# Starting the first row maxima of attention before batch 1's q, k and v products are finished

## The diff under test

Batch 0 is made as before. Of batch 1, only the two products of unit 2 (c = 0) are made before the maxima; TensorE then waits for unit 0's stacks and starts the maxima. The four calls for the products with c = 1 stand behind maxima 2 to 5, and the four quarters of v behind maxima 7 to 10. VectorE's two low parts stand behind maxima 5 and 8, its two halves of v behind 11 and 14. Batch 1's v goes to banks 3 and 4 in place of 0 and 1. ScalarE no longer waits for batch 0's v before it copies batch 1's transposed rows. For units 0 to 2 the two loads into the spare row are left out, and the first maximum of a unit waits for the twelve large loads alone.

```diff
@@ -893,6 +893,8 @@
                     eng.dma_start(qst[p0:p0 + DH, ubuf(U)].bitcast(F32),
                                   qk_dram[b % 2, c, src].rearrange("(g r d) n -> r d g n", r=2, d=DH)[par]
                                   ).then_inc(s_ld[ubuf(U)], 16)
+            if U < 3:
+                return
             for par in range(2):
                 r = 64 * par + 3 * DH
                 eng.dma_start(qst[r:r + 1, ubuf(U), :, :].bitcast(F32), xs_dram[SPARE:SPARE + 16, 0:P]
@@ -936,7 +938,7 @@
         def pe_max(eng, U, s):
             b, c = divmod(U, 2)
             if s == 0:
-                eng.wait_ge(s_ld[ubuf(U)], LOADS * (U // 3) + LOADS)
+                eng.wait_ge(s_ld[ubuf(U)], LOADS * (U // 3) + LOADS - 16 * 2)
             ring_free(eng, 33 * U + (s if s < 2 else s + 1))
             pair, par, qt = s // 8, s % 2, (s % 8) // 2
             nc.tensor.matmul(ps[:, max_bank(U, s), :], qst[:, ubuf(U), pair, qt * P:(qt + 1) * P],
@@ -1057,7 +1059,7 @@
 
         FIRST_QK = ((2, 3, 4, 5), (3, 4, 5, 7))
         FIRST_T = ((0, 1), (1, 2))
-        FIRST_V = ((7, 0), (0, 1))
+        FIRST_V = ((7, 0), (3, 4))
 
         def sp_first(eng):
             sp_parts(eng, 0, 0)
@@ -1067,6 +1069,10 @@
             for c in range(2):
                 sp_parts(eng, 1, c)
             sp_stack(eng, 1, 0)
+
+        def first_qk(eng, b, c, n, ks=range(DC)):
+            for k in ks:
+                pe_qk(eng, c, n, k, FIRST_QK[b][2 * c + n])
 
         def pe_first(eng):
             for b in range(2):
@@ -1080,26 +1086,30 @@
                     mm.then_inc(npr.tp, 1)
                 eng.wait_ge(npr.ev0, b + 1)
                 eng.wait_ge(npr.ev1, b + 1)
-                for c in range(2):
-                    for n in range(2):
-                        if b and c + n < 2:
-                            eng.wait_ge(s_lo, 2 * c + n + 2)
-                        elif b:
-                            eng.wait_ge(s_vs, 1)
-                        for k in range(DC):
-                            pe_qk(eng, c, n, k, FIRST_QK[b][2 * c + n])
                 if b:
-                    eng.wait_ge(s_vs, 2)
-                for i in range(TPB):
-                    pe_v(eng, i, FIRST_V[b][i // 2])
-
-            eng.wait_ge(s_lo, 8)
-            eng.wait_ge(s_vs, 4)
+                    eng.wait_ge(s_lo, 3)
+                    first_qk(eng, 1, 0, 0)
+                    first_qk(eng, 1, 0, 1)
+                else:
+                    for c in range(2):
+                        for n in range(2):
+                            first_qk(eng, 0, c, n)
+                    for i in range(TPB):
+                        pe_v(eng, i, FIRST_V[0][i // 2])
+            eng.wait_ge(s_lo, 4)
+            eng.wait_ge(s_vs, 2)
+
+        def pe_first_rest(eng, t):
+            if 2 <= t < 6:
+                first_qk(eng, 1, 1, (t - 2) // 2, ((t - 2) % 2,))
+            if t == 7:
+                eng.wait_ge(s_lo, 6)
+                pe_v(eng, 0, FIRST_V[1][0])
+            if t in (8, 9, 10):
+                pe_v(eng, t - 7, FIRST_V[1][(t - 7) // 2])
 
         def act_first(eng):
             for b in range(2):
-                if b:
-                    eng.wait_ge(s_v, 2)
                 for c in range(DC):
                     act_norm_chunk(eng, npr, b, c, FIRST_T[b][c])
                 for c in range(2):
@@ -1114,12 +1124,21 @@
                 eng.wait_ge(s_x1[xbuf(b)], 16)
                 dve_stats(eng, npr, b)
                 dve_rows(eng, npr, b, xn_n, (lambda: eng.wait_ge(npr.tp, 2)) if b else None)
-            for b in range(2):
-                for c in range(2):
-                    for n in range(2):
-                        dve_lo(eng, b, c, n, FIRST_QK[b][2 * c + n])
-                for half in range(2):
-                    dve_v(eng, b, half, FIRST_V[b][half])
+            for c in range(2):
+                for n in range(2):
+                    dve_lo(eng, 0, c, n, FIRST_QK[0][2 * c + n])
+            for half in range(2):
+                dve_v(eng, 0, half, FIRST_V[0][half])
+            for n in range(2):
+                dve_lo(eng, 1, 0, n, FIRST_QK[1][n])
+
+        def dve_first_rest(eng, t):
+            if t in (5, 8):
+                n = (t - 5) // 3
+                dve_lo(eng, 1, 1, n, FIRST_QK[1][2 + n])
+            if t in (11, 14):
+                half = (t - 11) // 3
+                dve_v(eng, 1, half, FIRST_V[1][half])
 
         def pool_first(eng):
             for b in range(2):
@@ -1138,6 +1157,8 @@
                 V, t = divmod(32 * (U + 1) + s + LEAD, 32)
                 if V < NU:
                     pe_max(eng, V, t)
+                if not scored:
+                    pe_first_rest(eng, s + LEAD)
                 if s == 25 and U + 1 < NU:
                     pe_max_row(eng, U + 1)
                 if scored:
@@ -1283,6 +1304,8 @@
                 V, t = divmod(32 * (U + 1) + s + LEAD, 32)
                 if V < NU:
                     dve_max(eng, V, t)
+                if not scored:
+                    dve_first_rest(eng, s + LEAD)
                 if vv is not None:
                     if s == 3:
                         dve_v(eng, vv, 0, A_BANK)
@@ -1693,6 +1716,7 @@
             pe_first(eng)
             for t in range(LEAD):
                 pe_max(eng, 0, t)
+                pe_first_rest(eng, t)
             for U in UNITS:
                 pe_unit(eng, U)
             pe_last(eng)
@@ -1735,6 +1759,7 @@
             dve_first(eng)
             for t in range(LEAD):
                 dve_max(eng, 0, t)
+                dve_first_rest(eng, t)
             for U in UNITS:
                 dve_unit(eng, U)
             e1[3](eng, dve_between)
```

## The program it belongs to

```python
x = x + 0.5 * ffn(layernorm(x), Wg, W1, W2)          # 8 experts, top 2, relu
x = x + attn(layernorm(x), W_qkv, b_qkv, W_out, b_out)
x = x + 0.5 * ffn(layernorm(x), Wg, W1, W2)

def attn(X):                                          # X: 8 x 512 x 256
    qkv = (einsum('bse,ef->bsf', X, W_qkv) + b_qkv).reshape(B, S, 16, 48)
    q, k, v = split(qkv, 3, axis=-1)                  # 16 channels a head
    a = softmax(einsum('bqhd,bkhd->bhqk', q, k) / 4)
    out = einsum('bhqk,bkhd->bqhd', a, v).reshape(B, S, 256)
    return einsum('bse,ef->bsf', out, W_out) + b_out
```

## Where the time went without the edit

| what | value |
|---|---|
| time, median of three runs | 1311.86 us (1309.86 to 1314.45) |
| the profiled execution's own time | 1321.34 us |
| its span | 1319.6 us |
| mean granted TensorE clock of the span | 0.97 |
| TensorE busy (matmuls) | 1155.7 us, 88% |
| VectorE busy | 770.5 us, 58% |
| one row maximum on VectorE (L967), mean over the kernel | 684 ns |
| the first 20 maxima of unit 0, from 430.33 us | 12.15 us |
| one low part on VectorE (L865) / one half of v (L871), in the ramp | 0.75 / 0.69 us |
| negated maxima row of unit 0 made (L955) | 450.21 us |
| exponentials begin (L985) | 456.62 us |

### One profiled run, no edit

How to read it: one execution, slowest core, us unless ns; L and a number is a source line. 1 busy time by engine, 2 the same in 40 slices (tenths; PEclk the granted TensorE clock), 3 DMA queues, 4 the chain that set the end, 5 groups by cost and what they waited for, 6 DMA issues and landing times.

```text
span 1319.6 us, 26653 instructions
## 1 busy us (share of the span) xinstructions
PE 1155.7 (88%) x7418; PEld 875.9 (66%) x7419; DVE 770.5 (58%) x2245; ACT 531.1 (40%) x1011; POOL 413.3 (31%) x326
## 2 busy tenths in 40 slices
PE   5550999999957899999999999999998998999994
PEld 4440999999954445555554555545453898999984
DVE  6773344444424976777778777777763465344332
ACT  2110222222232176565656566665666322222220
POOL 3786444444441000030301103030203245434334
PEclk9999999999988699999999999999998999899998
DMA  7746999998855845344544544344423788988774
GB/s 251 225 146 249 239 229 227 225 232 222 215 114 123 161 68 112 67 118 66 123 87 88 133 81 123 68 128 72 82 79 103 216 212 216 242 226 218 196 188 76
DMA packets 139206, 206.03 MB, mean 156 GB/s; under 512 B 18416, under 2 KB 77296, under 8 KB 138480
## 3 DMA queue, kind: packets, MB, share of 16 engines
q1 hardware_dynamic: 105552, 158.29, 46.3%
q0 software_dynamic: 27168, 36.19, 14.8%
q10 hardware_dynamic: 6400, 10.51, 2.7%
HBM read 139.01 MB, written 67.80 MB: 157 GB/s over the span
## 4 chain that ended last, share of the span: by engine, by line
PE 39%; DMA 27%; issue 11%; DVE 10%; POOL 6%; ACT 5%; POOLq 2%; ACTq 1%; DVEq 0%; SPq 0%
DMA x_after_ffn<-attn,tidx 14%; DMA out<-vs,tidx 11%; PE ps L978 7%; PE ps L998 7%; PE ps L942 7%; PE ps L843 5%; DVE mx L967 4%; POOL xs_lists L491 4%; PE ps L688 3%; ACT probs L985 2%; PE ps L1044 2%; PE ps L850 2%; PE ps L700 2%; PE ps L390 2%; POOLq L776 2%
## 5 line engine op out<-in xcount | busy, mean ns | idle before, releaser
L967 DVE TENSOR_REDUCE mx<-ps 128x1 f32<-128x512 f32 x512 | 333.0, 684 | 130.6 <-PE ps L942 128.9
L985 ACT ACTIVATE probs<-ps 128x512 f32<-128x512 f32 x512 | 293.5, 602 | 209.3 <-PE ps L978 202.2
L942 PE MATMUL ps<-kst,qst 128*128 128x512 f32 x512 | 254.6, 507 | 9.5 <-DVE mx L967 6.1
L978 PE MATMUL ps<-qst,kst 128*128 128x512 f32 x512 | 216.7, 426 | 8.2 <-ACT probs L985 6.3
L731 DVE SCALAR_TENSOR_TENSOR hidT_l<-ps,hidT_h 128x512 fp32r<-128x512 f32 x142 | 98.2, 692 | 163.7 <-ACT hidT_h L722 160.6
L700 PE MATMUL ps<-w2h,hidT_h 128*128 x568 | 172.5, 304 | 8.8 <-DVE hidT_l L731 8.6
L722 ACT ACTIVATE hidT_h<-ps 128x512 fp32r<-128x512 f32 x142 | 84.9, 598 | 206.9 <-PE ps L688 206.9
L779 POOL DMA_INDIRECT out<-vs,tidx x71 | 111.0, 1563 | 171.4 <-issue 57.8
L353 POOL TENSOR_TENSOR rstd<-veps,mhalf 128x4 f32<-128x4 f32 x24 | 25.3, 1053 | 439.4 <-DVE veps L328 439.3
L700 PE MATMUL ps<-w2h,hidT_l 128*128 x568 | 160.8, 283 | 0.0
L700 PE MATMUL ps<-kst,hidT_h 128*128 x568 | 160.6, 283 | 0.0
(11 more groups left out here) (170 smaller groups left out, 1313.5 us busy)
## 6 DMA issues: line engine op xcount, KB each, us to landing
probs<-in_L_ffn_W SPq DMA_DIRECT2D x142, 512.0 KB, 4.6
parts<-xs_lists SPq DMA_DIRECT2D x142, 130.0 KB, 3.7
qst<-qk_parts SPq DMA_DIRECT2D x96, 128.0 KB, 4.3
kst<-qk_parts SPq DMA_DIRECT2D x90, 128.0 KB, 5.7
qk_parts<-parts SPq DMA_DIRECT2D x28, 256.0 KB
qk_parts<-part SPq DMA_DIRECT2D x28, 256.0 KB
x<-in_L_attn_X SPq DMA_DIRECT2D x8, 512.0 KB, 4.4
scratch<-in_L_ffn_W ACTq DMA_DIRECT2D x8, 512.0 KB, 5.1
```

The costliest lines, as they stand in the source:

```text
L942: nc.tensor.matmul(ps[:, max_bank(U, s), :], qst[:, ubuf(U), pair, qt * P:(qt + 1) * P], kst[:, ubuf(U), 2 * pair + par, :], start=True, s ...
L967: nc.vector.tensor_reduce(mx[:, U % 2, col:col + 1], ps[:, max_bank(U, s), :], AXX, ALU.max).then_inc(s_red, 1)
L978: nc.tensor.matmul(ps[:, 4 + s % 2, :], kst[:, ubuf(U), 2 * pair + par, kt * P:(kt + 1) * P], qst[:, ubuf(U), pair, :], start=True, stop=T ...
L985: nc.scalar.activation(probs[:, (32 * U + s) % PSLOTS, :], ps[:, 4 + s % 2, :], ACT.Exp, scale=LOGIT_SCALE).then_inc(s_exp, 1)
```

## Forecast, written ahead of the run

VectorE's pace bounds the maxima once the stacks land at 425.8: 22.4 us plus 1.5 us of TensorE ends near 449.8 against 449.91, nothing gained; 1 to 2 us added for the clock. Forecast 1313.0 us, within 1309.0 to 1318.0.

## Timing with the edit

New time over old: 1.0096, so slower.

The kernel takes 1328.01 us (median of 6 runs, 1323.92 to 1332.32), the one before 1314.12 us in the same runs. The ratio is 1.0096, interval 1.0075 to 1.0117: 10 to 15 us slower, outside the forecast range.

The account below looks back on a forecast made before the run.

Parts of the forecast that it names:

- what the change frees is hidden by the stacks: Ramp before unit 0's maxima: 7.2 us of TensorE products moved away, but stacks land later, so TensorE idles over 3 us.
- TensorE would be ready near 422.5 us: Ramp: with 3.56 us of q and k products and 3.62 us of v moved, TensorE could start maxima then.
- when the stacks land: Unit 0's stack loads, 12 x 128 KB issued from 413.39 at 131 GB/s, take 12 us and land about 425.8.
- The 4 us: Start of unit 0's maxima: some 4 us earlier than the 430.33 of the kernel before.
- the maxima stretch: Unit 0's maxima: from 425.8 they end near 449.8 against 449.91, before 1 to 2 us added for the clock.
- 22.4 us of VectorE: Unit 0's maxima: 32 x 0.61 us, plus two low parts at 0.75 and two halves of v at 0.69.
- 1.5 us of TensorE in the way: Products of 0.89 us behind each of eight maxima exceed the 0.61 us pace; three-bank ring hides little: about 1.5 us.
- 1 to 2 us for the clock: During the maxima, after TensorE's idle stretch: clock may fall to 0.50, some products taking 1.8 us; adds 1 to 2 us.
- the row's way to the scores: From unit 0's maxima to the scores: TensorE-bound scores carry the shift to the end; no separate growth given.
- no change was likeliest: Whole kernel: within 0.3% of the time before, chance 0.66; faster by over 0.3% 0.12, slower by over 0.3% 0.22.
- The sum had 0 to 2 us: Ramp total: nothing gained at full clock, maxima ending near 449.8 against 449.91; 1 to 2 us added for the clock.
- The opposite case: Unit 0's maxima: half clock through all eight products, 7 us more, kernel 1319; slower by over 0.3% given 0.22.

## Review

### Why the prediction was wrong

**The main cause.** The new order put eight pieces of product work, and VectorE's four operations on their results, between unit 0's maxima, which are the only thing on the path there, and took almost nothing off the path in exchange, because the maxima wait for the stacks and not for those products. First maximum to finished row grew from 20.4 to 27.0 us while the first maximum came 0.5 us earlier; the late row then fell behind unit 2's stack loads on the DMA engines, and its way to the first score grew from 5.5 to 8.7 us. Together 9.3 us by the first score. With the new order alone the kernel took 1.0087 of the time before; with the two small loads dropped and the old order kept it took 0.9994.

**Right: what the change frees is hidden by the stacks.** The prediction said that TensorE would be ready near 422.5 us, that the stacks would not be there, and that TensorE would idle. In the trace after, its last product ends near 420.5 (21.5 us after the ramp's start, where the prediction's 422.5 is 20.9) and it waits 6.23 us for the k stack.

**Wrong in size: when the stacks land.** The prediction took 1.57 MB at 131 GB/s and put the landing at 425.8, 24.2 us after the ramp's start, which gave the maxima 4 us. The first maximum came 27.8 us after the start, and 26.4 to 27.3 us in the five other traces of the new order. The sum itself is 0.4 us off, since 413.39 and 12.0 us make 425.4. The 4 us were 0.5 in the trace after, and 1.0 to 1.9 in those five. Counted from the issue of the first load the prediction had 12.4 us, and the maxima started 14.3 to 15.0 us after it in all six; the last k load of the kernel after took 12.47 us from the end of its issue:

```profile
414.16 12.47 DMA kst<-qk_parts
```

The remaining 1.0 us of the trace after is batch 0's products, 10.06 us in place of 9.02, which put the issue itself later. The rate of a stretch did not give the landing of the last load. The time to landing of the k loads in the trace before comes nearer (up to 11.3 us, the last issued at 415.7: near 427, or 25.4 us after the start), and is still 1 us short of the earliest first maximum of the new order.

**Nearly right: the maxima stretch.** The prediction summed 22.4 us of VectorE, 1.5 us of TensorE in the way, and 1 to 2 us for the clock, about 25.5 in all. Measured, the stretch was 27.0 after, and 26.4 and 27.9 in the two other traces with this order and the wait left idle. The growth of 6.6 us splits so: VectorE's two low parts and two halves of v in it, 2 x 0.75 + 2 x 0.69 = 2.9 us; VectorE's waits for maxima after the first, 8.9 - 5.5 = 3.4 us by the trace after, where the kernel before has 0.0. Here are the three answers on VectorE's waits during the maxima (us in total, times, longest, which is the wait for the first maximum), of the kernel after, of the one with the wait filled, and of the one with the c = 1 products put back:

```profile
DVE mx L969 <- PE ps L944: 8.9, 7, 5.5
```

```profile
DVE mx L969 <- PE ps L944: 6.8, 6, 5.0
```

```profile
DVE mx L969 <- PE ps L944: 5.3, 3, 4.6
```

Less the first wait these are 3.4, 1.8 and 0.7 us; plus 2.9 they give 6.3, 4.7 and 3.6 us, beside the measured growth of 6.6, 4.8 and 3.5. This split is an account from the traces: no run moved VectorE's four operations alone. The clock's part is the step from 3.4 to 1.8: filling TensorE's idle wait with unused matmuls kept the granted clock at 1.00 and shortened the stretch from 27.0 to 25.2 us. The lower clock does not come from such a wait alone: the kernel before, which has none, shows 0.50 from 444 to 448 us. The Trainium skill, in "TensorE: Matmul & The Clock Gate", section "What's actually happening", says that the clock is set by how busy the array has been recently, at 1.2 GHz when idle and 2.4 GHz when busy. This case agrees: 6.2 us idle were followed by 5.6 us at a mean of 0.57, and with the wait filled it was 1.00 there.

**Missed: the row's way to the scores.** The prediction carried the end of the maxima to the scores unchanged. That put the growth of this step at nothing, without a reason. But SyncE's queue issues unit 2's twelve stack loads once batch 1's parts are stored, whatever unit 0's maxima are doing (450.11 before, 449.78 after; 48.1 to 50.8 us after the ramp's start in all six kernels where they are not held). The negated row was issued 0.4 us after the first of them before and 4.3 us after it in the changed kernel. Over six orders of the two the way from the row's copy to the first score is 4.5, 5.5, 6.3, 6.5, 8.7 and 9.4 us with the row -0.4, 0.4, 1.8, 2.5, 4.3 and 6.6 us behind. With the loads held until the row was written it was 4.1 us, and the kernel took 1.0024 of the time before in place of 1.0096: the largest repair of a single part. This multiplied the loss on the maxima: the 6.6 us by which they grew brought 3.2 us more with them, about half as much again. The row's two writes are issued on ScalarE's queue, the loads on SyncE's, and still the loads hold up the writes. That is what the Trainium skill states in "DMA: Bandwidth & Descriptors", section "Issuing engines are not separate DMA queues": DMAs started by different engines run on the same 16 DMA engines. The trace agrees: the same 8 KB took 7.5 us to land among the loads and 1.9 us without them.

**Slower where no change was likeliest.** The sum had 0 to 2 us; the ramp gave 9.3. Some 3.5 of the difference is the landing of the stacks, 3.2 the row's way, and the rest the maxima and the clock. The opposite case that the prediction named, half clock through all eight products with 7 us more, did not occur: the clock cost 1.8 us, and the kernel came out later than that case all the same.

**Off the ramp.** From unit 1's row to the first transposes of the last norm of attention the kernel before takes 512.7 us and the kernel after 515.0, 2.3 us more. Two stretches of 3.3 and 3.4 us at the lower clock lie there after and not before; this is one of them (the same stage before has 1.00):

```profile
790.60:794.00 3.40, 3.40 (x18) 0.72 (x11) 2.25 (x17) 0.31 (x1) 0.00 (x0) 0.59 0.81 155
```

9.2 and 2.3 make 11.5 us, inside the 10 to 15 of the ratio. The spans of these two traces differ by less, 5.9 us, because the stages ahead of the ramp and behind attention, which the change leaves alone, took 5.6 us more in the trace before (401.6 and 329.4 us, against 399.0 and 326.4). Such stretches occur at various places in every kernel here, the one with the old order and the dropped loads too, and the time off the ramp goes with their number: 512.7 us with one of them (before), 513.9 to 514.5 with two (the old order with the dropped loads, the c = 1 products back, fill and loads held), 514.9 to 515.8 with three (after, the new order alone, the wait filled, the loads held). Whether the change brings more of them is open, with one trace for each kernel.

### What to carry to other kernels

Before work is moved out of the way of a chain, look for what else that chain waits for: here the loads landed 25 to 28 us into the ramp in either order, so products taken from in front of them bought 0.5 us, and at most 1.9. The place for such work is the wait itself: with four of the eight pieces back in it the maxima took 3.1 us less and began no later. Work put between steps that run at one engine's pace is paid in full on that engine and again wherever another engine's piece is longer than the pace. A small write on the critical path should be issued before bulk loads that nobody needs yet, whatever queue either is on: here that took the kernel from 1.0096 to 1.0024 of the time before. When a change makes such a write late, check what it now stands behind.

### What was not expected of the hardware

Two writes of 8 KB took 1.9 us to land on quiet DMA engines, 4.3 us when issued just behind the first of twelve loads of 128 KB, 7.5 us when issued 4.3 us behind the first, and 8.0 us when 6.6 us behind. Issued 0.4 us ahead of the first of those loads they took 2.7 us. Leaving out the two small loads for each of three units (8 KB each), whose issue takes 1.14 to 1.25 us of SyncE's queue, changed nothing that can be measured: ratio 0.9994.
